# A fused attention and routed low-rank layer on one core: the gates' product in fp32r with remainders, and VectorE instructions put in another order

## The chip, the core and the metric

The kernel runs on one core of a Trainium2 chip. The metric is device time in microseconds (us) of one execution; a kernel's figure is the median of several runs. Five engines work side by side, each through its own instruction stream in order, and wait for each other through semaphores: TensorE (PE; its weight loads are PEld), VectorE (DVE), ScalarE (ACT), GpSimd (POOL) and SyncE (SP, which only issues DMAs here).

## The reference

x has 16 sequences of 256 rows of 128 floats; everything is float32. An attention block with two heads and a norm on either side is followed by a feed-forward block, again between two norms. The feed-forward block picks one of four low-rank experts (ranks 1, 2, 4, 8, together 15) for each row and adds its product, scaled by the softmax weight of that expert, to a dense product.

```python
def attn(x):                                   # (16, 256, 128)
    q, k, v = heads(x @ Wq + bq), heads(x @ Wk + bk), heads(x @ Wv + bv)   # 2 heads of 64
    q, k = rotate_upper_half(q), rotate_upper_half(k)
    p = softmax(q @ k.T / sqrt(64))
    return merge(p @ v) @ Wo + bo

def ffn(x):
    base = x @ W.T
    proj = l2norm(x @ Wp.T + bp)
    lw = softmax(proj @ l2norm(sim) * exp(min(temp, CLAMP)))     # 4 experts
    ret = where(arange(4) == argmax(lw), lw, 0)
    return base + sum_e ret[e] * ((x @ Wd[e].T) @ Wu[e].T)

x = x + layernorm(attn(layernorm(x)))
x = x + layernorm(ffn(layernorm(x)))
```

## The kernel before

The 16 sequences form 8 pairs, numbered 0 to 7 (PAIRS = 8, LAST = 7). A pair is four tiles of 128 rows (PT = 4) and four units (2 sequences x 2 heads). Each engine's program is written out by hand as a prologue (weights are folded), seven passes (`for a in PASSES`, a = 0 to 6) and a hand-ordered ending for pair 7. A pass overlaps four pairs: the attention of pair a, the projections and rotations of pair a+1, the residual and second norm of pair a-1, and the routing and low-rank product of pair a-2 (`done` in the code). So the routing and the low-rank product stand in passes 2 to 6 for pairs 0 to 4, and in the ending for pairs 5, 6 and 7. There is no scheduler and no planner: the order of calls in a pass is the order of each engine's instructions.

The parts that matter here, with the lines that the profile names:

- TensorE in a pass: the transposes of the second unit's probabilities (L1331 into ps_b), `turn_gated` (L1371, transposes pair a-2's gates), `weigh(a, 0)` (L1341 into ps_a), `low_rank` (L1377), `weigh(a, 1)` (L1341 into ps_b), then the last of four fp32r projections (L1298 to L1300), the transposes of the third unit, and `turn_x2` (L1352), which waits for all four residual additions of pair a-1.
- `low_rank` multiplies the transposed gates by the up-projection. The gates of a row lie in one of four lanes of 32 columns, by tile; the up-projection wu_z has one block of 32 rows for each tile, with zeros elsewhere. So two fp32 matmuls of 64 rows and 256 columns, one for two tiles each, add the product into ps_z beside the dense one.
- ScalarE copies the transposed gates out of PSUM (`gated_copy`, L468) behind the copy of the second unit's probabilities (L445).
- VectorE computes the gates (`gates`, L786), the maxima of the scores (`row_max`, L677, one for each unit), the residual additions of pair a-1 (`residual_y`, L697, one for each tile), statistics of pair a+3 (`gap`, `mean`, `variance`, L651 to L661) and much else. The gate and routing steps are called `below_top` (L750), `length` (L746), `keys` and so on.
- GpSimd rotates q and k of pair a+1 in two calls of `rope` in a pass, three instructions each (L279, L282, L285, 128x256), and takes powers of small tiles (L263, L290, L294, L302, L306). The first rope of a pass starts when ScalarE has copied the second projected tile (L425).

## Time and profile before

| what | value |
|---|---|
| median of 3 runs | 148.81 us (148.78 to 148.84) |
| the profiled execution | 148.89 us; its span in the trace 147.1 us, so 1.8 us lie around it |
| granted TensorE clock over the span | 0.992 of full |
| TensorE busy | 133.4 us (91%) in 903 matmul records |
| VectorE busy | 128.9 us (88%) in 567 instructions |
| ScalarE busy | 111.2 us (76%) |
| GpSimd busy | 86.8 us (59%) in 153 instructions |
| DMA | 4.83 MB, a mean of 33 GB/s |

Busy time overlaps between engines, and a high share alone does not say which engine sets the time; for that one follows the chain of work that ended last and, in a pass, what each engine waits for. An fp32 matmul is two records in the trace (two runs over its columns); an fp32r matmul and an fp32 transpose are one. Matmul records overlap, so the cost of one is read from the distance between starts. The same holds for VectorE and ScalarE, whose records overlap by some 0.08 us.

### The profile page before, as it was taken

To read this page: it belongs to the slowest core of one execution; us is meant where nothing else is said; L and a number is where in the kernel's file an instruction comes from. 1 tells how busy PE (TensorE), PEld (TensorE's weight loads), DVE (VectorE), ACT (ScalarE), POOL (GpSimd) and SP (SyncE) were. 2 spreads that over 40 slices of the span, in tenths; PEclk is the share of its full clock that TensorE was granted. 3 is DMA by queue.
4 is the path that set the end of the run, shared out by engine and by line. 5 is a ranking of instruction groups with operands and counts; after the bars stand their busy time and mean duration, and the time that the engine had idled before them with its cause. 6 is when DMAs were issued, how large, how long until landed. Compare 5 with 4: busy or idle time off the path is not lost.

```text
span 147.1 us, 3147 instructions
## 1 busy us (share of the span) xinstructions
PE 133.4 (91%) x903; PEld 109.1 (74%) x903; DVE 128.9 (88%) x567; ACT 111.2 (76%) x376; POOL 86.8 (59%) x153
## 2 busy tenths in 40 slices
PE   0989689999989999999999999999999999997950
PEld 0567467888779878887989698879887987885730
DVE  6878869989797999999999999889988989899953
ACT  3656495886979699979987998799889948855360
POOL 6320905740929495949594958595855493357652
PEclk9999999999999999999999999999999999999996
DMA  2633240000000000200020002000200020000024
GB/s 85 194 102 99 74 136 3 7 0 0 2 4 0 2 0 0 71 4 0 2 71 7 0 0 71 4 0 0 71 7 0 2 71 0 4 0 0 2 71 143
DMA packets 5266, 4.83 MB, mean 33 GB/s; under 512 B 594, under 2 KB 5250, under 8 KB 5250
## 3 DMA queue, kind: packets, MB, share of 16 engines
q1 hardware_dynamic: 5104, 4.51, 9.7%
q8 instruction: 7, 0.11, 0.4%
q10 hardware_dynamic: 146, 0.13, 0.3%
q14 instruction: 9, 0.07, 0.2%
HBM read 2.54 MB, written 2.10 MB: 32 GB/s over the span
## 4 chain that ended last, share of the span: by engine, by line
PE 68%; DVE 19%; ACT 4%; issue 2%; POOL 2%; DMA 2%; POOLq 1%; DVEq 0%; ACTq 0%
PE ps_s L1321 9%; PE ps_a L1341 9%; PE ps_z L1364 5%; PE ps_b L1341 4%; PE ps_c L1341 4%; PE ps_a L1331 4%; PE ps_b L1331 2%; PE ps_s L1352 2%; PE ps_c L1310 2%; PE ps_z L1377 2%; DVE neg_max L677 2%; PE ps_s L1310 2%; PE ps_c L1331 2%; PE ps_b L1291 2%; PE ps_d L1300 2%
## 5 line engine op out<-in xcount | busy, mean ns | idle before, releaser
L439 ACT ACTIVATE probs<-ps_s,neg_max 128x256 f32<-128x256 f32 x60 | 25.2, 484 | 9.7 <-DVE neg_max L677 9.7
L677 DVE TENSOR_REDUCE neg_max<-ps_s 128x2 f32<-128x512 f32 x30 | 20.3, 683 | 2.3 <-PE ps_s L1321 2.3
L697 DVE SCALAR_TENSOR_TENSOR x_all<-y_all,rsy,x_all 128x128 f32<-128x128 f32 x32 | 16.6, 544 | 1.5 <-POOL rsy L294 0.7
L1321 PE MATMUL ps_s<-qk_t 64*128 64x256 f32 x120 | 17.1, 403 | 0.0
L1341 PE MATMUL ps_a<-v_all,probs_t 128*128 128x129 f32 x120 | 16.5, 280 | 0.0
L1341 PEld LDWEIGHTS ps_a<-v_all,probs_t 128*128 128x128 f32 x120 | 14.6, 191 | 2.0 <-issue 2.0
L1321 PEld LDWEIGHTS ps_s<-qk_t 64*128 64x128 f32 x120 | 10.4, 187 | 5.0 <-issue 4.3
L306 POOL TENSOR_TENSOR std<-ve,root 128x4 f32<-128x4 f32 x7 | 7.1, 1013 | 9.1 <-DVE ve L718 9.1
L279 POOL TENSOR_TENSOR turn<-qk,sin_x 128x256 f32<-128x256 f32 x15 | 11.0, 732 | 2.4 <-ACT qk L425 2.3
L282 POOL TENSOR_TENSOR qk<-qk,cos_x 128x256 f32<-128x256 f32 x15 | 11.3, 752 | 1.2
L294 POOL TENSOR_TENSOR rsy<-var_y,power 128x4 f32<-128x4 f32 x6 | 6.1, 1023 | 9.4 <-ACT sq_y L450 9.4
L285 POOL TENSOR_TENSOR qk<-qk,turn 128x256 f32<-128x256 f32 x15 | 10.9, 724 | 1.2
L290 POOL TENSOR_TENSOR inv_norm<-norm,power 128x4 f32<-128x4 f32 x7 | 7.2, 1026 | 7.2 <-DVE norm L746 7.2
L263 POOL TENSOR_TENSOR rs<-ve,power 128x4 f32<-128x4 f32 x7 | 7.1, 1007 | 5.9 <-DVE ve L661 5.9
L445 ACT ACTIVATE probs_t<-ps_a 128x512 f32<-128x512 f32 x15 | 8.9, 596 | 1.3 <-PE ps_a L1331 1.3
L450 ACT ACTIVATE sq_y<-y_all 128x129 f32<-128x129 f32 x32 | 9.5, 303 | 0.4 <-DVE y_all L690 0.4
L1364 PE MATMUL ps_z<-w_z,x_t 128*128 128x190 f32 x48 | 9.5, 325 | 0.0
L1331 PE MATMUL ps_a<-ident,probs 128*128 128x128 f32 x60 | 9.0, 273 | 0.3 <-DVE y_all L690 0.3
L1341 PE MATMUL ps_b<-v_all,probs_t 128*128 128x129 f32 x64 | 9.0, 283 | 0.0
L1341 PEld LDWEIGHTS ps_b<-v_all,probs_t 128*128 128x128 f32 x64 | 7.8, 191 | 1.7 <-issue 1.7
L1341 PE MATMUL ps_c<-v_all,probs_t 128*128 128x129 f32 x64 | 8.6, 276 | 0.2 <-ACT probs_t L445 0.2
L1331 PEld LDWEIGHTS ps_a<-ident,probs 128*128 128x128 f32 x60 | 7.2, 141 | 1.4 <-ACT probs L439 0.5
(341 smaller groups left out, 432.0 us busy)
## 6 DMA issues: line engine op xcount, KB each, us to landing
x_all<-x SPq DMA_DIRECT2D x7, 256.0 KB, 2.7
out<-x_all SPq DMA_DIRECT2D x7, 256.0 KB, 2.2
x_all<-x SPq DMA_DIRECT2D x2, 128.0 KB, 2.7
out<-x_all SPq DMA_DIRECT2D x2, 128.0 KB, 1.7
w_raw<-w_attn ACTq DMA_DIRECT2D x1, 128.0 KB, 2.7
w_raw<-w_attn SPq DMA_DIRECT2D x1, 128.0 KB, 2.8
bo_bp<-vectors SPq DMA_DIRECT2D x1, 80.0 KB, 3.6
ffn_raw<-w_ffn SPq DMA_DIRECT2D x1, 71.5 KB
```

The source lines that it names most:

```text
L279: pool.tensor_tensor(turn[:, b, :, :, :], swapped, sin_x[:, :, :, :, :].rearrange("p t g h i -> p (t g) h i"), ALU.mult).then_inc(rope_mid, 1)
L282: pool.tensor_tensor(spatial, spatial, cos_x[:, :, :, :, :].rearrange("p t g h i -> p (t g) (h i)"), ALU.mult).then_inc(rope_mid, 1)
L285: pool.tensor_tensor(spatial, spatial, turn[:, b, :, :, :].rearrange("p g h i -> p g (h i)"), ALU.add).then_inc(rope_done, 1)
L439: last = act.activation(probs[:, u, j, :], scores_of(n, u)[:, j * T:(j + 1) * T], ACT.Exp, bias=neg_max[:, u, j:j + 1])
L445: act.activation(probs_t[:, u, :, :], unit_of(n, u)[:, :].rearrange("p (a t) -> p a t", a=TILES), ACT.Copy).then_inc(pt_out, 1)
L450: last = act.activation(sq_y[:, t, :], y_all[:, n * PT + t, :], ACT.Square, scale=E ** -0.5, accum_out=var_y[:, t:t + 1])
L677: dve.tensor_reduce(neg_max[:, u, :], scores_of(n, u)[:, :].rearrange("p (j k) -> p j k", j=TILES), AX.X, ALU.max, negate=True).then_inc(m ...
L697: dve.scalar_tensor_tensor(x_all[:, rows(n, t)], y_all[:, n * PT + t, 0:E], rsy[:, t:t + 1], x_all[:, rows(n, t)], ALU.mult, ALU.add).then ...
L1321: last = pe.matmul(scores_of(n, 2 * b + h)[:, j * T:(j + 1) * T], qk_t[r, b, 0, j * P:(j + 1) * P], qk_t[r, b, 1, :], start=True, stop=True)
L1331: last = pe.transpose(unit_of(n, u)[:, i * T + j * P:i * T + (j + 1) * P], probs[:, u, j, i * P:(i + 1) * P], ident[:, :])
L1341: last = pe.matmul(unit_of(n, u)[:, j * VW:(j + 1) * VW], probs_t[:, u, i, j * P:(j + 1) * P], v_all[:, at:at + VW], start=(i == 0), stop= ...
L1364: last = pe.matmul(z_of(n, k)[:, t, :], x2_t[:, 2 * k + t, :], w_z[:, :], start=(t == 0), stop=False, skip_group_check=True)
```

## The change

`low_rank` becomes fp32r. The gates and the up-projection are each split in a value rounded to fp32r and a remainder, and both lie in the 32-column lane of a row's tile: columns 0 to 14 hold the rounded gates, columns 15 to 29 what rounding left. The up-projection's rows are written twice into wu_raw for this. Two new tiles, wz_hi and wz_lo (128 x 4 x 128, fp32r), hold the rounded up-projection under all 30 rows of a lane and its remainder under the first 15. So `low_rank` is four fp32r matmuls of 128 rows and 256 columns where two fp32 matmuls of 64 rows stood. GpSimd builds wz_hi and wz_lo once, at the end of pass 1, with two multiplications of 128x512 by masks of ones. Pair 7 keeps the old way (`end_low_rank`).

VectorE writes the gates twice (`gates`: once rounded, once whole) and subtracts (`gates_low`), for pairs 0 to 6. `gated_ready`, for which `turn_gated` waits, now comes from `gates_low`. In a pass the third unit's `row_max` moves behind `residual_y` of tiles 1 and 2, and `mean` and `variance` of pair a+3 move down, behind the first unit's heads.

```diff
-            pool.tensor_copy(wu_raw[:, :, 0:2], ups[:, :, 0:2].to_broadcast([P, PT, 2]))
...
+            for at in (0, RANK):
+                pool.tensor_copy(wu_raw[:, :, at:at + 2], ups[:, :, 0:2].to_broadcast([P, PT, 2]))
...
+                if a == 1:
+                    pool.wait_ge(post_dve, 3)
+                    pool.tensor_tensor(wz_hi[:, :, :], up_hi[:, :].bitcast(F32).unsqueeze(1).to_broadcast([P, PT, E]),
+                                       block_hi[:, :].unsqueeze(2).to_broadcast([P, PT, E]), ALU.mult)
+                    pool.tensor_tensor(wz_lo[:, :, :], up_lo[:, :].unsqueeze(1).to_broadcast([P, PT, E]),
+                                       block_lo[:, :].unsqueeze(2).to_broadcast([P, PT, E]), ALU.mult).then_inc(wz_ready, 1)
...
+            dve.memset(block_hi[:, :], 0.0)
+            dve.memset(block_lo[:, :], 0.0).then_inc(blocks_zero, 1)
...
+            for t in range(PT):
+                dve.memset(block_hi[LANE * t:LANE * t + 2 * RANK, t:t + 1], 1.0)
+                dve.memset(block_lo[LANE * t:LANE * t + RANK, t:t + 1], 1.0)
...
-                dve.tensor_tensor(gated[:, :, 0:RANK], picked[:, :, :], rank_wide(total), ALU.mult).then_inc(gated_ready, 1)
+                dve.tensor_tensor(gated[:, :, 0:RANK].bitcast(F32R), picked[:, :, :], rank_wide(total), ALU.mult)
+                dve.tensor_tensor(gate[:, :, :], picked[:, :, :], rank_wide(total), ALU.mult).then_inc(gate_link, 1)
+
+            def gates_low(n):
+                dve.wait_ge(gate_link, n + 1)
+                dve.tensor_tensor(gated[:, :, RANK:2 * RANK], gate[:, :, :], gated[:, :, 0:RANK], ALU.subtract).then_inc(gated_ready, 1)
...
-                    for t in range(PT):
-                        rr = slice(LANE * t, LANE * (t + 1))
-                        last = dve.tensor_copy(wu_z[rr, t, :], ps_z0[rr, 0:E])
+                    dve.tensor_copy(up_hi[:, :], ps_z0[:, 0:E]).then_inc(up_link, 1)
+                    for t in range(2):
+                        rr = slice(LANE * t, LANE * t + RANK)
+                        dve.tensor_copy(wu_z[rr, t, :], ps_z0[rr, 0:E])
+                    dve.wait_ge(up_link, 1)
+                    last = dve.tensor_tensor(up_lo[:, :], ps_z0[:, 0:E], up_hi[:, :].bitcast(F32), ALU.subtract)
...
                 if done:
                     gates(a - 2)
-                if has(a + 3):
-                    mean(a + 3)
-                    variance(a + 3)
-                if now:
-                    row_max(a, 2)
                 if last_:
                     residual_y(a - 1, 1)
+                if done:
+                    gates_low(a - 2)
+                if last_:
                     residual_y(a - 1, 2)
                 if now:
+                    row_max(a, 2)
                     row_max(a, 3)
...
                     add_head(a, 0, 1)
+                if has(a + 3):
+                    mean(a + 3)
                 if last_:
                     residual_y(a - 1, 3)
                     stats_2(a - 1, 2)
+                if has(a + 3):
+                    variance(a + 3)
+                if last_:
                     stats_2(a - 1, 3)
...
             gates(LAST - 2)
             add_head(LAST, 2, 0)
+            gates_low(LAST - 2)
             add_head(LAST, 2, 1)
...
             gates(LAST - 1)
             end_length(0)
+            gates_low(LAST - 1)
...
-                    r = slice(2 * k * LANE, 2 * (k + 1) * LANE)
-                    pe.matmul(z_of(n, k)[:, :, RW:ZW], gated_t[r, :], wu_z[r, 2 * k:2 * k + 2, :],
-                              start=False, stop=True, skip_group_check=True).then_inc(z_done, 1)
+                    z = z_of(n, k)[:, :, RW:ZW]
+                    pe.matmul(z, gated_t[:, :], wz_hi[:, 2 * k:2 * k + 2, :], start=False, stop=False, skip_group_check=True)
+                    pe.matmul(z, gated_t[:, :], wz_lo[:, 2 * k:2 * k + 2, :], start=False, stop=True,
+                              skip_group_check=True).then_inc(z_done, 1)
```

Three places show what stands where. First VectorE in the middle of pass 2 (passes 3 and 4 read the same), from the inverse of the softmax sum (`total`) to the fourth unit's maximum, before:

```order
L780 RECIPROCAL total<-total 128x4
L651 TENSOR_TENSOR tmp1<-stats1 128x4
L652 SCALAR_TENSOR_TENSOR tmp1<-stats1 128x4
L786 TENSOR_TENSOR gated<-picked,total 128x4x15
L656 SCALAR_TENSOR_TENSOR mean1<-tmp1,stats1 128x4
L657 SCALAR_TENSOR_TENSOR tmp1<-tmp1 128x4
L661 SCALAR_TENSOR_TENSOR ve1<-tmp1 128x4
L677 TENSOR_REDUCE neg_max<-ps_s0 128x2
L697 SCALAR_TENSOR_TENSOR x_all<-y_all,rsy,x_all 128x128 x2
L677 TENSOR_REDUCE neg_max<-ps_s1 128x2
```

and of the change:

```order
L796 RECIPROCAL total<-total 128x4
L667 TENSOR_TENSOR tmp1<-stats1 128x4
L668 SCALAR_TENSOR_TENSOR tmp1<-stats1 128x4
L802 TENSOR_TENSOR gated<-picked,total 128x4x15
L803 TENSOR_TENSOR gate<-picked,total 128x60
L713 SCALAR_TENSOR_TENSOR x_all<-y_all,rsy,x_all 128x128
L807 TENSOR_TENSOR gated<-gate,gated 128x4x15
L713 SCALAR_TENSOR_TENSOR x_all<-y_all,rsy,x_all 128x128
L693 TENSOR_REDUCE neg_max<-ps_s0 128x2
L693 TENSOR_REDUCE neg_max<-ps_s1 128x2
```

The two residual additions now stand ahead of both maxima, with the subtraction between them; pass 1 has the same order without the gate rows. Second TensorE in pass 2, from `turn_gated` on, before:

```order
L1371 MATMUL ps_d<-ident,gated 128x128
L1341 MATMUL ps_a<-v_all,probs_t 128x129 x4
L1377 MATMUL ps_z<-wu_z,gated_t 128x2x128 x2
L1341 MATMUL ps_b<-v_all,probs_t 128x129 x4
L1298 MATMUL ps_d<-w_up,xn_low 128x512
```

and of the change:

```order
L1401 MATMUL ps_d<-ident,gated 128x128
L1371 MATMUL ps_a<-v_all,probs_t 128x129 x4
L1409 MATMUL ps_z<-wz_hi,gated_t 128x2x128
L1410 MATMUL ps_z<-wz_lo,gated_t 128x2x128
L1409 MATMUL ps_z<-wz_hi,gated_t 128x2x128
L1410 MATMUL ps_z<-wz_lo,gated_t 128x2x128
L1371 MATMUL ps_b<-v_all,probs_t 128x129 x4
```

Nothing moved there; four instructions stand for two. Third GpSimd at the end of pass 1, of the change, with the last two rotation steps ahead and pass 2's first powers behind:

```order
L285 TENSOR_TENSOR qk<-qk,cos_x 128x8x32
L288 TENSOR_TENSOR qk<-qk,turn 128x8x32
L312 TENSOR_TENSOR eps<-ve,eps 128x4
L313 TENSOR_TENSOR least<-ve,tiny 128x4
L377 TENSOR_TENSOR wz_hi<-up_hi,block_hi 128x512
L379 TENSOR_TENSOR wz_lo<-up_lo,block_lo 128x512
L293 TENSOR_TENSOR inv_norm<-norm,power 128x4
L297 TENSOR_TENSOR rsy<-var_y,power 128x4
```

The two rows of wz_hi and wz_lo are new; before, inv_norm followed least at once.

## Rows read from the trace of the kernel before

**Rows 1.** The page, part 4: chain that ended last, share of span by engine.

```profile
PE 68%; DVE 19%; ACT 4%; issue 2%; POOL 2%; DMA 2%; POOLq 1%; DVEq 0%; ACTq 0%
```

**Rows 2.** Timeline of TensorE, pass 4: start, us, engine, line, operation, tiles, count.

```profile
82.85 0.27 PE L1371 MATMUL ps_d<-ident,gated 128*128 128x128 f32 x1
82.95 1.06 PE L1341 MATMUL ps_a<-v_all,probs_t 128*128 128x129 f32 x8
83.94 0.70 PE L1377 MATMUL ps_z<-wu_z,gated_t 64*128 64x256 f32 x4
84.58 1.16 PE L1341 MATMUL ps_b<-v_all,probs_t 128*128 128x129 f32 x8
85.49 0.47 PE L1298 MATMUL ps_d<-w_up,xn_low 128*128 128x512 f32 x1
```

**Rows 3.** Timeline of TensorE, prologue (fp32r, 256 columns) and pass 0.

```profile
18.55 0.36 PE L1448 MATMUL ps_a<-w_up,xn_low 128*128 128x256 f32 x1
18.75 0.28 PE L1449 MATMUL ps_a<-w_up,xn_up 128*128 128x256 f32 x1
18.87 0.28 PE L1450 MATMUL ps_a<-w_low,xn_up 128*128 128x256 f32 x1
...
26.76 1.06 PE L1341 MATMUL ps_b<-v_all,probs_t 128*128 128x129 f32 x8
27.57 0.48 PE L1298 MATMUL ps_d<-w_up,xn_low 128*128 128x512 f32 x1
```

**Rows 4.** Timeline of ScalarE, pass 4: the copy of the transposed gates.

```profile
83.54 0.27 ACT L468 ACTIVATE gated_t<-ps_d 128x128 f32<-128x128 f32 x1
```

**Rows 5.** Timeline of pass 1: TensorE, then GpSimd and VectorE; idle before, releaser.

```profile
41.76 0.60 PE L1331 MATMUL ps_c<-ident,probs 128*128 128x128 f32 x4
42.96 0.66 PE L1352 MATMUL ps_s<-ident,x_all 128*128 128x128 f32 x4 [0.61 <-DVE x_all L697]
...
38.58 0.73 POOL L279 TENSOR_TENSOR turn<-qk,sin_x 128x256 f32<-128x256 f32 x1
...
38.06 0.17 DVE L656 SCALAR_TENSOR_TENSOR mean<-tmp,stats 128x4 f32<-128x4 f32 x1
...
39.43 1.65 DVE L697 SCALAR_TENSOR_TENSOR x_all<-y_all,rsy,x_all 128x128 f32<-128x128 f32 x2
```

**Rows 6.** Timeline of pass 4: VectorE from residual to gates, then GpSimd's first rotation.

```profile
81.24 0.34 DVE L697 SCALAR_TENSOR_TENSOR x_all<-y_all,rsy,x_all 128x128 f32<-128x128 f32 x1
81.50 0.17 DVE L780 RECIPROCAL total<-total 128x4 f32<-128x4 f32 x1
...
81.72 0.21 DVE L786 TENSOR_TENSOR gated<-picked,total 128x60 f32<-128x60 f32 x1
81.85 0.15 DVE L656 SCALAR_TENSOR_TENSOR mean<-tmp,stats 128x4 f32<-128x4 f32 x1
...
82.25 0.73 POOL L279 TENSOR_TENSOR turn<-qk,sin_x 128x256 f32<-128x256 f32 x1 [0.16 <-ACT qk L425]
```

**Rows 7.** Timeline of the turn from pass 1 to pass 2, four engines.

```profile
47.86 0.20 POOL L310 TENSOR_TENSOR least<-ve,tiny 128x4 f32<-128x4 f32 x1
49.39 0.20 DVE L750 TENSOR_TENSOR below<-route,top 128x60 f32<-128x60 f32 x1
50.04 0.68 DVE L677 TENSOR_REDUCE neg_max<-ps_s 128x2 f32<-128x512 f32 x1
52.38 0.41 ACT L429 ACTIVATE v_all<-ps_b 128x256 f32<-128x256 f32 x1
53.23 0.66 PE L1331 MATMUL ps_b<-ident,probs 128*128 128x128 f32 x4
```

**Rows 8.** Group by line on GpSimd: busy us, mean ns of one, idle before.

```profile
L282 POOL TENSOR_TENSOR qk<-qk,cos_x 128x256 f32<-128x256 f32 x15 | 11.3, 752 | 1.2
```

**Rows 9.** Timeline of the ending: VectorE's last gates and TensorE behind them.

```profile
140.50 0.19 DVE L904 TENSOR_TENSOR gated_e<-picked_e,total_e 128x30 f32<-128x30 f32 x1
140.74 0.30 PE L1404 MATMUL ps_c<-ident,gated_e 128*64 128x128 f32 x1 [0.28 <-DVE gated_e L904]
```

More of the change, by code:

```diff
@@ L108, in layer @@
         picked = sb("picked", [P, PT, RANK])
-        gated, gated_t = sb("gated", [P, PT, LANE]), sb("gated_t", [P, P])
+        gate, gated, gated_t = sb("gate", [P, PT, RANK]), sb("gated", [P, PT, LANE]), sb("gated_t", [P, P], F32R)
+        up_hi, up_lo, block_hi, block_lo = sb("up_hi", [P, E], F32R), sb("up_lo", [P, E]), sb("block_hi", [P, PT]), sb("block_lo", [P, PT])
+        wz_hi, wz_lo = sb("wz_hi", [P, PT, E], F32R), sb("wz_lo", [P, PT, E], F32R)
         sq_z, var_z, rsz = sb("sq_z", [P, PT, E]), sb("var_z", [P, PT]), sb("rsz", [P, PT])
@@ L161, in layer @@
         post_mm, post_dve, post_link, ups_ready = sem("post_mm"), sem("post_dve"), sem("post_link"), sem("ups_ready")
+        blocks_zero, up_link, wz_ready, gate_link = sem("blocks_zero"), sem("up_link"), sem("wz_ready"), sem("gate_link")
         link1, var1, pool1, rstd1 = sem("link1"), sem("var1"), sem("pool1"), sem("rstd1")
@@ L343, in _ @@
             ups = ffn_raw[:, E:E + RANK].unsqueeze(1)
-            pool.tensor_copy(wu_raw[:, :, 0:2], ups[:, :, 0:2].to_broadcast([P, PT, 2]))
-            pool.tensor_copy(wu_raw[:, :, 2:4], ups[:, :, 3:8:4].to_broadcast([P, PT, 2]))
-            for _, lo, hi, at in REST:
-                last = pool.tensor_copy(wu_raw[:, :, lo:hi], ups[:, :, at:at + hi - lo].to_broadcast([P, PT, hi - lo]))
+            for at in (0, RANK):
+                pool.tensor_copy(wu_raw[:, :, at:at + 2], ups[:, :, 0:2].to_broadcast([P, PT, 2]))
+                pool.tensor_copy(wu_raw[:, :, at + 2:at + 4], ups[:, :, 3:8:4].to_broadcast([P, PT, 2]))
+                for _, lo, hi, first in REST:
+                    last = pool.tensor_copy(wu_raw[:, :, at + lo:at + hi], ups[:, :, first:first + hi - lo].to_broadcast([P, PT, hi - lo]))
             last.then_inc(ups_ready, 1)
@@ L626, in _ @@
             last.then_inc(dve_consts, 1)
+            dve.wait_ge(blocks_zero, 1)
+            for t in range(PT):
+                dve.memset(block_hi[LANE * t:LANE * t + 2 * RANK, t:t + 1], 1.0)
+                dve.memset(block_lo[LANE * t:LANE * t + RANK, t:t + 1], 1.0)
             dve.wait_ge(iotas, 2)
@@ L1106, in _ @@
                     gates(a - 2)
-                if has(a + 3):
-                    mean(a + 3)
-                    variance(a + 3)
+                if last_:
+                    residual_y(a - 1, 1)
+                if done:
+                    gates_low(a - 2)
+                if last_:
+                    residual_y(a - 1, 2)
                 if now:
                     row_max(a, 2)
-                if last_:
-                    residual_y(a - 1, 1)
-                    residual_y(a - 1, 2)
-                if now:
                     row_max(a, 3)
@@ L1130, in _ @@
                     stats_2(a - 1, 2)
+                if has(a + 3):
+                    variance(a + 3)
+                if last_:
                     stats_2(a - 1, 3)
@@ L1374, in low_rank @@
                 pe.wait_ge(dt_out, n + 1)
+                if n == 0:
+                    pe.wait_ge(wz_ready, 1)
                 for k in range(2):
[L1376 to L1378 removed]
+                    z = z_of(n, k)[:, :, RW:ZW]
+                    pe.matmul(z, gated_t[:, :], wz_hi[:, 2 * k:2 * k + 2, :], start=False, stop=False, skip_group_check=True)
+                    pe.matmul(z, gated_t[:, :], wz_lo[:, 2 * k:2 * k + 2, :], start=False, stop=True,
+                              skip_group_check=True).then_inc(z_done, 1)
             def end_turn_x2(k):
```

## The prediction

> **What bounds the kernel now.** I read the chain that ended last first: 68% of the span is TensorE's and 19% VectorE's [rows 1]. Then TensorE's timeline of a steady pass: in pass 4 the transposition of the gates, the weighing of two units, the low-rank product between them and the next projection follow start on start, with no idle time printed [rows 2]. So in passes 2 to 6 a nanosecond off TensorE's stream is a nanosecond off the time, as long as what it waits for comes early enough. Pass 1 is different: there TensorE sat idle 0.61 us until VectorE had done a residual addition [rows 5]. At the turn into pass 2 and in the ending I look at what has little slack, since the change adds work there [rows 7, 9].
>
> **The low-rank product, passes 2 to 6.** Before, from the start of the first unit's weighing to the projection behind the second's: 85.49 - 82.95 = 2.54 us [rows 2]. In it the product takes 84.58 - 83.94 = 0.64, the first weighing 0.99, the second 0.91. A weighing that has no 64-row product ahead and an fp32r matmul behind took 27.57 - 26.76 = 0.81 [rows 3]. So the two changes between 128 and 64 rows cost some 0.1 us each, and the new product, which uses all 128 rows, has none. An fp32r matmul of 256 columns behind fp32 work takes 18.75 - 18.55 = 0.20 from start to start, the next ones 0.12 each [rows 3]. New: 0.81 + 0.20 + 3 x 0.12 + 0.81 = 2.18, a gain of 0.36. But ScalarE writes the transposed gates until 83.54 + 0.27 = 83.81 [rows 4], and the first matmul would like to start at 82.95 + 0.81 = 83.76 and its weights some 0.1 earlier. That copy follows the second unit's transposes, which TensorE does ahead of all this, so it doesn't come earlier; the copy becomes what the product waits for. I take 0.09 of the gain as lost: 0.27 a pass, with bounds 0.16 (the wake-up and weight load wholly exposed, another 0.1) and 0.36. Five passes: **-1.35** (-0.8 to -1.8). For pairs 5 and 6 the product lies in the ending, where TensorE waits for others, and I count nothing.
>
> **VectorE's order in pass 1.** The two residual additions took 1.65 us together while GpSimd's rotation ran, which had begun at 38.58 [rows 5]; one alone lets the next instruction start 0.26 after its own start, 81.50 - 81.24 [rows 6]. In the new order they take the place of the old mean, 38.06 [rows 5], and start there and at 38.32, so both are through by 38.58. That takes 1.65 - 2 x 0.26 = 1.1 us from VectorE's path to the fourth residual addition, less an estimated 0.2 for the mean, which now stands ahead of it. TensorE was released by that addition at 42.96 [rows 5]; 0.9 earlier is 42.06. Its transposes ahead began at 41.76, and four of them at 0.10 to 0.11 each (82.95 - 82.85 for one [rows 2]) end the block at 42.20. So the wait is gone, 42.96 - 42.20. Gain **-0.75**; at worst 0, if something else in the pass was as late, at best 0.76.
>
> **VectorE's order in passes 2 to 6.** The gates are written at 81.72; a 60-column instruction moves the next by 0.13 [rows 6]. So the second writing starts 0.13 later, the first residual at 0.25, the subtraction at 0.25 + 0.26 = 0.51, that is 82.23 in pass 4, and ends near 82.44. `turn_gated` needs it at 82.85 [rows 2]: hidden with 0.4 to spare. The rotation starts at 82.25 [rows 6], 0.02 later, so the second residual will be held until 82.98 and the third maximum starts only near 83.06. It lasts 0.68 [rows 7] and ends near 83.74, while ScalarE copies the gates until 83.81 [rows 4] and a tile of v behind that, ahead of that unit's exponentials: hidden too. Behind that VectorE is some 0.8 ahead. Cost 0.
>
> **Building wz.** Two GpSimd multiplications of 128x512 now stand behind the guards that ended at 47.86 + 0.20 = 48.06 [rows 7]. The nearest price is 0.75 for 256 columns [rows 8]. 512 cost no less than that and, with a fixed part, a little less than twice, 1.5; I take 1.4 each, so until about 50.86. VectorE's `below` at 49.39 reads two SBUF tiles [rows 7], as the residuals do that took 0.82 each, in step with rotation steps of 0.73, where 0.34 is normal [rows 5, 6]. I read that as: such an instruction is held until GpSimd's current one ends. Then `below` is 1.4 late; GpSimd itself arrives some 0.25 earlier against TensorE, as pass 1 frees VectorE, so 1.15. Behind `below` stands the second unit's maximum (50.04), behind that ScalarE's exponentials and its copy of v, which ended at 52.38 + 0.41 = 52.79 and frees ps_b for the transposes at 53.23 [rows 7]. Slack: 0.44 there, and by my estimate 0.1 before the exponentials, which ScalarE reaches only then. TensorE waits 1.15 - 0.54 = 0.6. The same delay puts the gates' subtraction behind the rotation's start, so `turn_gated` waits another 0.2 (not held) to 0.7 (held). Sum **+1.0**. Lower bound 0.3 (held for no more than the 0.73 that the rows show: 0.73 - 0.54 = 0.2, and a little for `turn_gated`), upper 1.4.
>
> The Trainium skill ("SBUF — State Buffer", section "SBUF: two separate sides") says that VectorE and GpSimd share a pair of ports under an exclusive lock: whichever starts first keeps it for its whole instruction, and a VectorE instruction with two SBUF inputs is blocked fully meanwhile. The residuals' 1.65 us agree with it. By that rule the hold grows with the longer instruction and the term is 1.0; with a hold no longer than any seen, 0.3, which would make the sum 0.7 lower.
>
> **The ending.** Four VectorE instructions are added, each 0.12, in front of work that VectorE does back to back: two for pair 5, ahead of the heads whose end lets TensorE transpose pair 5's gates, and two for pair 6, ahead of the routing of pair 7. TensorE still waited 0.28 for the last gates, at 140.50 + 0.19 [rows 9], so VectorE is the path. 4 x 0.12 = 0.48, less a little for gaps: **+0.4** (0.2 to 0.5).
>
> **What I cost at nothing.** Five more small GpSimd copies in the prologue, before a long wait of GpSimd; ten small VectorE memsets, covered by an instruction on `pos` that waits for GpSimd's own memsets anyway; on VectorE up_hi, up_lo and two copies in place of four copies. If these covers were gone, they would cost the instructions' own time once, under 1 us in all. Pass 0 also changes order: its third maximum comes earlier, but the mean and variance fall beside the second rotation; I take 0, with 0.3 either way.
>
> **Sum.** -1.35 - 0.75 + 1.0 + 0.4 = -0.7. Against the profiled execution's 148.89: 148.19. The median of the runs is 0.08 lower, so **148.1**.
>
> **The rivals.**
> 1. *wz is cheap and the product starts unheld.* For it: no hold over 0.82 us was seen, and GpSimd may be through by the time that matters. -1.8 - 0.75 + 0.3 + 0.3 = -1.95: 146.9.
> 2. *Slower: the subtraction loses the race against the rotation.* Its margin in passes 3 and 4 is 0.02 us (0.51 against 82.25 - 81.72 = 0.53 [rows 6]); passes 5 and 6, without statistics of a further pair, I count as safe. If the rotation starts first, the subtraction is held to 82.98, the transposition of the gates at 82.85 waits 0.3, the second residual is held by the next rotation step as well, to about 83.8, and the third maximum then ends near 84.5, which I estimate at 0.15 more at the fourth unit's transposes. Passes 3 and 4 then lose 0.2 each instead of gaining 0.27: +0.95. Sum +0.25; with wz at its upper bound +0.65. Centre 149.2. The Trainium skill ("SBUF — State Buffer", section "SBUF: two separate sides") gives the ports to whoever starts first, which by that rule makes this rival a matter of those 0.02 us.
> 3. *No change.* The fp32r product gains only 0.05 a pass, since waiting for ScalarE's copy, its own weight loads and the loss of overlap with its neighbours eat the rest: -0.25 - 0.75 + 0.9 + 0.3 = +0.2: 148.9. Against it: fp32r matmuls kept 0.12 in the prologue.
>
> **Chances.** A difference under 0.2% (0.3 us) is about what a measurement of this kernel can't tell from no change. The forecast (147.5 to 148.5) 0.5, rival 1 0.17, rival 2 0.18, rival 3 0.15. So faster by more than 0.3: 0.65 (all of the first two but 0.02); within: 0.17; slower: 0.18. The range 147.0 to 149.2 leaves out half of rival 1's tail and half of rival 2's; the likeliest case alone has 147.5 to 148.5.
>
> **What would show it.** Right: in passes 3 to 6 the four fp32r matmuls start 0.12 apart and the pass is 0.25 to 0.35 shorter; the idle time before `turn_x2` in pass 1 is gone; at the turn to pass 2 `below` or `length` lasts over 1 us, and TensorE idles before the second unit's transposes or `turn_gated`. Wrong: `turn_gated` idles in passes 3 and 4 (rival 2); `below` lasts 0.2 (rival 1); the product starts 0.2 or more after ScalarE's copy (rival 3).

## The result, and the profile after

| | before | changed | ratio, 95% interval |
|---|---|---|---|
| median of six runs each, us | 148.82 (148.78 to 149.34) | 147.14 (146.94 to 147.58) | 0.989 (0.988 to 0.990) |
| profiled execution, us | 148.89 | 147.57 | |

The change is faster by 1.7 us. The forecast was 148.1, faster by 0.7: the sign held, and 147.14 lies inside the range of 147.0 to 149.2 but below the forecast's own 147.5 to 148.5; the size forecast was under half of the one measured. The six runs of the changed kernel also lie in two groups, 146.9 to 147.2 and 147.6. In 23 executions, over all measurings below, 7 were near 147.0 and 16 between 147.4 and 148.2. That four of these first six lie in the faster group is luck: the median of all 23 is 147.58, faster by 1.3. One execution below, of the kernel with the statistics moved from pass 2 on, took 191.72 us at a granted clock of 0.678, where all others had 0.975 to 0.998, and is left out, with the only profile of that kernel.

The steady pass first. Timeline of TensorE in pass 4 of the changed kernel, to be held against [rows 2], and of ScalarE, against [rows 4]:

```profile
82.06 1.06 PE L1371 MATMUL ps_a<-v_all,probs_t 128*128 128x129 f32 x8
82.97 0.38 PE L1409 MATMUL ps_z<-wz_hi,gated_t 128*128 128x256 f32 x1
83.19 0.28 PE L1410 MATMUL ps_z<-wz_lo,gated_t 128*128 128x256 f32 x1
83.31 0.28 PE L1409 MATMUL ps_z<-wz_hi,gated_t 128*128 128x256 f32 x1
83.43 0.28 PE L1410 MATMUL ps_z<-wz_lo,gated_t 128*128 128x256 f32 x1
83.54 1.05 PE L1371 MATMUL ps_b<-v_all,probs_t 128*128 128x129 f32 x8
84.35 0.47 PE L1328 MATMUL ps_d<-w_up,xn_low 128*128 128x512 f32 x1
...
82.65 0.27 ACT L478 ACTIVATE gated_t<-ps_d 128x128 fp32r<-128x128 f32 x1
```

From the first weighing to the projection it is 84.35 - 82.06 = 2.29 us, where it was 2.54. The fp32r matmuls start 0.22 and then 0.12 apart. The first stands 0.91 behind the weighing (0.82 in pass 2 of the same execution, where the copy had been done) and 0.05 behind the end of ScalarE's copy, 82.65 + 0.27 = 82.92: it waits for that copy.

Pass 1, against [rows 5]: TensorE, VectorE's residual additions, GpSimd's rotation.

```profile
41.61 0.60 PE L1361 MATMUL ps_c<-ident,probs 128*128 128x128 f32 x4
42.05 0.60 PE L1382 MATMUL ps_s<-ident,x_all 128*128 128x128 f32 x4
...
37.95 0.61 DVE L713 SCALAR_TENSOR_TENSOR x_all<-y_all,rsy,x_all 128x128 f32<-128x128 f32 x2
...
38.51 0.74 POOL L282 TENSOR_TENSOR turn<-qk,sin_x 128x256 f32<-128x256 f32 x1
```

The two additions stand ahead of the rotation and take 0.61 together instead of 1.65; `turn_x2` follows its neighbour by 0.44, with no idle time printed.

The turn into pass 2, against [rows 7], of this execution, which belongs to the slower group:

```profile
46.81 1.05 POOL L377 TENSOR_TENSOR wz_hi<-up_hi,block_hi 128x512 fp32r<-128x512 f32 x1
47.80 1.05 POOL L379 TENSOR_TENSOR wz_lo<-up_lo,block_lo 128x512 fp32r<-128x512 f32 x1
...
47.92 0.95 DVE L762 TENSOR_TENSOR norm<-norm,least 128x4 f32<-128x4 f32 x1
48.87 0.19 DVE L766 TENSOR_TENSOR below<-route,top 128x60 f32<-128x60 f32 x1
49.51 0.68 DVE L693 TENSOR_REDUCE neg_max<-ps_s 128x2 f32<-128x512 f32 x1
...
52.35 0.63 PE L1361 MATMUL ps_b<-ident,probs 128*128 128x128 f32 x4
53.41 0.33 PE L1401 MATMUL ps_d<-ident,gated 128*128 128x128 f32 x1 [0.43 <-DVE gated L807]
...
52.56 0.72 POOL L282 TENSOR_TENSOR turn<-qk,sin_x 128x256 f32<-128x256 f32 x1 [0.17 <-ACT qk L435]
52.60 0.76 DVE L807 TENSOR_TENSOR gated<-gate,gated 128x60 f32<-128x60 f32 x1
```

The two multiplications start 0.99 apart. While the second runs, `length`, an instruction of four columns, lasts 0.95 (0.15 elsewhere); `below`, behind it, is not held. Then the gates' subtraction starts 0.04 behind the rotation and is held 0.76, and TensorE waits.

In pass 4 the same subtraction starts ahead of the rotation, against [rows 6], VectorE and then GpSimd:

```profile
81.36 0.21 DVE L807 TENSOR_TENSOR gated<-gate,gated 128x60 f32<-128x60 f32 x1
81.50 0.82 DVE L713 SCALAR_TENSOR_TENSOR x_all<-y_all,rsy,x_all 128x128 f32<-128x128 f32 x1
...
81.38 0.78 POOL L282 TENSOR_TENSOR turn<-qk,sin_x 128x256 f32<-128x256 f32 x1 [0.16 <-ACT qk L435]
```

The ending, against [rows 9]: TensorE's waits for pairs 5 and 6, and the last gates.

```profile
128.71 0.30 PE L1401 MATMUL ps_b<-ident,gated 128*128 128x128 f32 x1 [0.17 <-DVE y_all L706]
...
136.12 0.33 PE L1401 MATMUL ps_b<-ident,gated 128*128 128x128 f32 x1 [0.47 <-DVE gated L807]
...
139.17 0.19 DVE L925 TENSOR_TENSOR gated_e<-picked_e,total_e 128x30 f32<-128x30 f32 x1
139.41 0.30 PE L1437 MATMUL ps_c<-ident,gated_e 128*64 128x128 f32 x1
```

In the kernel before, the transpositions for pairs 5 and 6 show no wait; here they wait 0.17 and 0.47 for VectorE, and the last gates' transposition, which had waited 0.28, shows none.

To see where time is gained, the same instruction of TensorE is followed through two profiled executions: its start in one less its start in the kernel before. By how much that difference changes over a stretch is what the stretch gained (-) or lost (+). Pass 1, for instance: the block ahead of `turn_x2` 41.61 - 41.76 = -0.15, `turn_x2` 42.05 - 42.96 = -0.91, so -0.76 by then, and 0.06 to 0.08 more behind it. The stretches: pass 0; pass 1; the turn, up to pass 2's first weighing; pass 2's product, up to its next projection; the rest of passes 2 to 6; the ending, up to the last gates' transposition. The start of the program is left out: from one execution to the next it differs by some tenths, with the wait for the first transfers.

| kernel (one profiled execution, us) | pass 0 | pass 1 | turn | product 2 | rest to 6 | ending | sum |
|---|---|---|---|---|---|---|---|
| changed, 147.57 | -0.15 | -0.84 | +0.71 | -0.37 | -1.07 | +0.38 | -1.34 |
| changed, 147.06 | -0.14 | -0.84 | +0.17 | -0.35 | -1.05 | +0.30 | -1.90 |
| order alone, 147.76 | -0.15 | -0.84 | 0.00 | 0.00 | -0.05 | -0.09 | -1.13 |
| fp32r alone, 149.30 | -0.02 | -0.03 | +0.26 | -0.35 | +0.10 | +0.35 | +0.32 |
| wz early, 147.14 | -0.14 | -0.60 | 0.00 | -0.25 | -1.07 | +0.30 | -1.77 |
| wz early, bias moved, 147.08 | -0.12 | -0.82 | 0.00 | -0.25 | -1.07 | +0.38 | -1.88 |
| and old product in the ending, 146.79 | -0.14 | -0.56 | 0.00 | -0.25 | -1.07 | -0.32 | -2.33 |
| and copies on ScalarE, 146.33 | -0.14 | -0.86 | 0.00 | -0.24 | -1.08 | -0.32 | -2.65 |
| subtraction first, 148.21 | -0.13 | -0.84 | +0.18 | -0.35 | +0.11 | +0.30 | -0.71 |
| subtraction last, 148.95 | -0.13 | -0.84 | +0.94 | -0.36 | +0.12 | +0.30 | +0.04 |
| statistics late, 147.77 | +0.34 | -0.79 | +0.34 | -0.35 | -1.00 | +0.38 | -1.07 |

### The profile page after: what moved, and what is told of

It reads as the page before. It is cut to its first block, busy times and chain, and to the rows that moved or that the text cites. A ratio compares the mean times of both kernels' runs of the same rounds, so it can differ in the third digit from the quotient of the medians.

```text
span 145.8 us, 3179 instructions
## 1 busy us (share of the span) xinstructions
PE 132.0 (91%) x903; PEld 110.4 (76%) x903; DVE 126.7 (87%) x591; ACT 111.3 (76%) x376; POOL 90.4 (62%) x160
## 3 DMA queue, kind: packets, MB, share of 16 engines
HBM read 2.54 MB, written 2.10 MB: 32 GB/s over the span
## 4 chain that ended last, share of the span: by engine, by line
PE 70%; DVE 16%; ACT 4%; issue 3%; POOL 2%; DMA 2%; POOLq 1%; DVEq 0%; ACTq 0%
PE ps_a L1371 9%; PE ps_s L1351 9%; PE ps_z L1394 5%; PE ps_b L1371 5%; PE ps_c L1371 4%; PE ps_a L1361 4%; PE ps_b L1361 3%; PE ps_c L1361 3%; PE ps_s L1340 2%; PE ps_s L1382 2%; PE ps_d L1330 2%; PE ps_d L1328 2%; PE ps_d L1329 2%; PE ps_b L1321 2%; PE ps_c L1340 2%
## 5 line engine op out<-in xcount | busy, mean ns | idle before, releaser
L693 DVE TENSOR_REDUCE neg_max<-ps_s 128x2 f32<-128x512 f32 x30 | 19.7, 679 | 0.6 <-PE ps_s L1351 0.5
L713 DVE SCALAR_TENSOR_TENSOR x_all<-y_all,rsy,x_all 128x128 f32<-128x128 f32 x32 | 12.5, 403 | 1.6 <-POOL rsy L297 0.7
L285 POOL TENSOR_TENSOR qk<-qk,cos_x 128x256 f32<-128x256 f32 x15 | 12.0, 798 | 1.2
L1371 PE MATMUL ps_b<-v_all,probs_t 128*128 128x129 f32 x64 | 8.5, 275 | 0.0
L1371 PEld LDWEIGHTS ps_c<-v_all,probs_t 128*128 128x128 f32 x64 | 7.8, 192 | 0.5 <-ACT probs_t L455 0.5
```

The costliest lines, as they stand in the source:

```text
L285: pool.tensor_tensor(spatial, spatial, cos_x[:, :, :, :, :].rearrange("p t g h i -> p (t g) (h i)"), ALU.mult).then_inc(rope_mid, 1)
L693: dve.tensor_reduce(neg_max[:, u, :], scores_of(n, u)[:, :].rearrange("p (j k) -> p j k", j=TILES), AX.X, ALU.max, negate=True).then_inc(m ...
L713: dve.scalar_tensor_tensor(x_all[:, rows(n, t)], y_all[:, n * PT + t, 0:E], rsy[:, t:t + 1], x_all[:, rows(n, t)], ALU.mult, ALU.add).then ...
L1371: last = pe.matmul(unit_of(n, u)[:, j * VW:(j + 1) * VW], probs_t[:, u, i, j * P:(j + 1) * P], v_all[:, at:at + VW], start=(i == 0), stop= ...
```

## Experiments

Ratios are against the kernel before, run beside each on the same chip (medians 148.88 to 149.00 there). The diffs show calls without their conditions (`if done:` and the like), several to a line; `...` marks a cut.

### The two halves apart

VectorE's order alone, in the kernel before (residual additions ahead of the third maximum, mean and variance behind):

```diff
-mean(a + 3); variance(a + 3); row_max(a, 2); residual_y(a - 1, 1); residual_y(a - 1, 2); row_max(a, 3)
+residual_y(a - 1, 1); residual_y(a - 1, 2); row_max(a, 2); row_max(a, 3)
...
+mean(a + 3)
 residual_y(a - 1, 3); stats_2(a - 1, 2)
+variance(a + 3)
 stats_2(a - 1, 3)
```

> The kernel before with VectorE's new order in the passes alone (residual additions ahead of the third maximum, mean and variance behind it), the product in fp32 as it was. Theory A (terms add up): pass 1 gains 0.76, pass 0 some 0.17, passes 2 to 6 nothing although both residual additions now start ahead of the rotation: 147.9. Rival B (the order is worth something in every pass, and the product less than its 0.25): 147.4 or less. Rival C (the order only makes room for the two new instructions): 148.6 to 148.8.

Measured 147.95, ratio 0.994 (0.993 to 0.995): theory A. Pass 1 gives 0.84, pass 0 0.15, and passes 2 to 6 nothing; nothing is what the prediction had costed for passes 2 to 6.

fp32r alone: the changed kernel with the old order, the subtraction between mean and variance.

```diff
 gates(a - 2)
+mean(a + 3); gates_low(a - 2); variance(a + 3); row_max(a, 2)
 residual_y(a - 1, 1)
-gates_low(a - 2)
 residual_y(a - 1, 2)
-row_max(a, 2)
 row_max(a, 3)
...
-mean(a + 3)
...
-variance(a + 3)
```

> The changed kernel with VectorE's old order in the passes; the subtraction of the gates stands between mean and variance. Theory A (terms add up): product -1.3, wz +0.1 to +0.7, ending +0.4, no gain in passes 0 and 1: 147.9 to 148.4. Rival B (the product needs the new order: with two more instructions ahead of the two held residual additions the fourth unit's maximum comes late and TensorE waits in every pass): 148.8 or more, and idle time before the fourth unit's transposes in passes 2 to 6.

Measured 149.27, ratio 1.002 (1.001 to 1.003): slower than before. The product gained its 0.25 to 0.35 a pass, but the table's "rest" shows it given back: 0.57 in pass 2, 0.24 in pass 5, 0.21 in pass 6. Pass 5, VectorE and then TensorE:

```profile
97.04 0.69 DVE L693 TENSOR_REDUCE neg_max<-ps_s 128x2 f32<-128x512 f32 x1 [0.16 <-PE ps_s L1350]
97.64 1.71 DVE L713 SCALAR_TENSOR_TENSOR x_all<-y_all,rsy,x_all 128x128 f32<-128x128 f32 x2
...
100.85 0.33 DVE L713 SCALAR_TENSOR_TENSOR x_all<-y_all,rsy,x_all 128x128 f32<-128x128 f32 x1
...
100.62 0.60 PE L1360 MATMUL ps_c<-ident,probs 128*128 128x128 f32 x4
101.24 0.66 PE L1381 MATMUL ps_s<-ident,x_all 128*128 128x128 f32 x4
```

and the same in the kernel before:

```profile
97.01 0.69 DVE L677 TENSOR_REDUCE neg_max<-ps_s 128x2 f32<-128x512 f32 x1 [0.55 <-PE ps_s L1321]
...
100.80 0.34 DVE L697 SCALAR_TENSOR_TENSOR x_all<-y_all,rsy,x_all 128x128 f32<-128x128 f32 x1
...
100.82 0.60 PE L1331 MATMUL ps_c<-ident,probs 128*128 128x128 f32 x4
101.26 0.60 PE L1352 MATMUL ps_s<-ident,x_all 128*128 128x128 f32 x4
```

The two additions are held 1.71, the fourth ends at 100.85 + 0.33 = 101.18, and `turn_x2` starts behind it, 0.62 after its neighbour instead of 0.44. So rival B had the time right and the place wrong: TensorE waits for the fourth residual addition, not for the fourth maximum. In passes 3 and 4, where one addition started ahead of the rotation's second step (69.01 against 69.07 in pass 3) and went free, it doesn't wait. The kernel before had this wait just covered, 100.80 + 0.34 = 101.14 against 101.26; a shorter TensorE stream uncovers it, and the new order is what covers it again. VectorE's two added instructions aren't the cause in pass 5: the third maximum waits for its scores in both kernels. In pass 2, where the two additions start 1.0 later than before (54.95 against 53.94), wz's delay is likely to add to it; no run separates the two. The halves alone sum to -1.13 + 0.32 = -0.81 in these executions, together they give -1.34 to -1.90.

### wz built at the end of pass 0

```diff
-if a == 1:
+if a == 0:
     pool.wait_ge(post_dve, 3)
```

> The two multiplications that build wz stand at the end of GpSimd's pass 0 instead of pass 1; GpSimd is idle there from 31.4 to 36.5 us, and from 32.5 on up_hi and up_lo are ready. Theory A (wz costs because it holds VectorE at the turn to pass 2): the length's maximum lasts 0.15 instead of 0.95, the second unit's transposes come 0.1 earlier, the subtraction of pass 2 starts some 0.4 before the rotation, no wait before the transposition of the gates: 146.9 in all executions, none at 147.6. Rival B (wz costs nothing, TensorE's wait in pass 2 has another cause, such as the first use of the new weights): 147.1, the wait before the transposition of the gates stays. A loss instead (147.4 or more) if the early building holds VectorE's work of pass 0.

Measured 147.19 (147.14 to 147.40), ratio 0.989 (0.988 to 0.990). The turn costs 0.00, so the whole +0.71 or +0.17 there was wz. Some 0.1 of it came back at once, as the product of pass 2 gains 0.35 to 0.37 behind that delay and 0.25 without it; net, wz cost some 0.6 or 0.07. But pass 1 gains 0.24 less. VectorE and GpSimd at the end of pass 0:

```profile
33.02 0.64 DVE L969 COPY bias_b<-bo_bp 128x32 f32<-128x32 f32 x1
...
32.58 1.04 POOL L377 TENSOR_TENSOR wz_hi<-up_hi,block_hi 128x512 fp32r<-128x512 f32 x1 [1.23 <-DVE up_lo L955]
```

A copy of 32 columns from SBUF to SBUF was held 0.64; the changed kernel has it at 0.17. It has one input. The Trainium skill ("SBUF — State Buffer", section "SBUF: two separate sides") counts an fp32 SBUF-to-SBUF copy among the VectorE operations that need the shared ports; this row agrees. So the copy was moved as well:

```diff
 elif part == 1:
+    dve.tensor_copy(bias_b[:, 0:PROJ], bo_bp[:, E:E + PROJ])
     dve.wait_ge(post_mm, 1)
...
 elif part == 4:
-    dve.tensor_copy(bias_b[:, 0:PROJ], bo_bp[:, E:E + PROJ])
```

> wz built at the end of pass 0, and the one copy between SBUF tiles that this held there (part of the bias, 0.64 us instead of 0.17) moved ahead of it, to the middle of pass 0. Theory A: the 0.22 that the early building still cost at the scores of pass 1 is gone and nothing of wz is left on the path: 0.2 below the early building beside the same kernel before, a ratio of 0.987. Rival B (the 0.22 came from elsewhere): the scores of pass 1 still come 0.2 late, ratio 0.9885.

147.03 (146.93 to 147.28), ratio 0.987 (0.986 to 0.989): pass 1 is back at -0.82, and nothing of wz is left on the path. The 0.2 between the two kernels shows in the profiles; the intervals of the times overlap. Against the faster group of the changed kernel this is no gain, -1.88 beside -1.90; what it takes away is the lost race of pass 2, where the subtraction now starts 0.02 ahead of the rotation.

### Which of three instructions comes behind the rotation

Subtraction ahead of the second residual addition:

```diff
+gates_low(a - 2)
 residual_y(a - 1, 1)
-gates_low(a - 2)
 residual_y(a - 1, 2)
```

> The changed kernel with the subtraction of the gates ahead of the second residual addition instead of behind it, in every pass. Theory A (one close race in pass 2 makes the two groups of times): the subtraction starts some 0.15 us ahead of the rotation, lasts 0.2, and TensorE no longer waits before the transposition of the gates of pass 2; nothing near 147.7 from that place. What may come instead: the residual addition now starts as the rotation does, and where it loses, the third maximum of pass 2 comes 0.66 later and turn_x2 of that pass waits up to 0.4. So 147.0 to 147.2, or up to 147.5 with the idle time at turn_x2. Rival B (TensorE's wait in pass 2 isn't the lock): the subtraction of pass 2 lasts 0.7 again and the time stays at 147.7.

148.21, ratio 0.995 (0.994 to 0.997), 0.7 above theory A's 147.5 and 0.5 above rival B's 147.7. The subtraction wins, but now the addition starts 0.03 behind the rotation, loses, and takes the next with it (VectorE, GpSimd, TensorE in pass 2):

```profile
52.50 0.22 DVE L807 TENSOR_TENSOR gated<-gate,gated 128x60 f32<-128x60 f32 x1
52.63 1.65 DVE L713 SCALAR_TENSOR_TENSOR x_all<-y_all,rsy,x_all 128x128 f32<-128x128 f32 x2
...
52.60 0.73 POOL L282 TENSOR_TENSOR turn<-qk,sin_x 128x256 f32<-128x256 f32 x1 [0.17 <-ACT qk L435]
...
56.92 0.66 PE L1381 MATMUL ps_s<-ident,x_all 128*128 128x128 f32 x4 [0.28 <-DVE x_all L713]
57.58 0.66 PE L1360 MATMUL ps_a<-ident,probs 128*128 128x128 f32 x4
```

TensorE loses at `turn_x2` and again at the block behind it, 0.7 in pass 2 and 0.4 in pass 4. I had priced only the first of these. In pass 4 the addition is held although its start is recorded 0.02 ahead of the rotation's (VectorE, GpSimd):

```profile
81.62 1.71 DVE L713 SCALAR_TENSOR_TENSOR x_all<-y_all,rsy,x_all 128x128 f32<-128x128 f32 x2
...
81.64 0.74 POOL L282 TENSOR_TENSOR turn<-qk,sin_x 128x256 f32<-128x256 f32 x1 [0.16 <-ACT qk L435]
```

Subtraction behind both additions:

```diff
 residual_y(a - 1, 1)
-gates_low(a - 2)
 residual_y(a - 1, 2)
+gates_low(a - 2)
```

> The changed kernel with the subtraction of the gates behind both residual additions, so that in every pass the rotation has started when its turn comes. Theory A (what is held waits to the end of the rotation's step, and TensorE's transposition of the gates waits with it): passes 2 to 6 lose 0.5 to 1.2 each: 149.7 to 153. Rival B (a late subtraction is hidden, since other work can take the place): within 0.3 of the changed kernel.

148.95 (148.44 to 149.59), ratio 1.001 (0.999 to 1.002): the change's whole gain is gone, though theory A had expected a larger loss, 149.7 or more. The waits of TensorE (us in total, times, longest):

```profile
PE ps_d L1400 <- DVE gated L807: 1.5, 4, 0.6
```

Four waits, not five: in pass 3 all of VectorE's work came early enough. By the starts they cost 0.44 to 0.50 each in passes 4 to 6. Behind such a wait the product gains 0.3 to 0.36 instead of 0.25, since ScalarE is then free when the transposition ends, so a pass loses 0.14 net. This is close to the prediction's rival 2, a little below its price of 0.2 a pass.

### The two groups of times

The changed kernel, timed again:

> The changed kernel once more, unchanged, for the spread of its executions and a second profile. Theory A (one close race): the six executions lie in two groups, 146.9 to 147.2 and 147.6, because in pass 2 the subtraction of the gates and GpSimd's rotation start within 0.04 us of each other; where the subtraction comes second it is held 0.55 us and TensorE waits for it. So the times fall into the same two groups again, 0.5 apart, and a profile of 147.1 would show the subtraction of pass 2 lasting 0.2 where it lasted 0.76, and no idle time before the transposition of the gates; a profile of 147.6 shows it held. Rival B (the spread comes from elsewhere, transfers or the start): a profile of the faster group shows the subtraction of pass 2 held 0.76 all the same.

147.70 (146.98, five from 147.43 to 147.79), ratio 0.991 (0.990 to 0.993): two groups. The profile, at 147.69, has the subtraction at 0.77. Next, the fourth statistics and the gap's two instructions behind the maxima:

```diff
-stats(a + 3, 3)
 sum_exps(a - 2); residual_y(a - 1, 0); invert_sum(a - 2)
-gap(a + 3)
 gates(a - 2)
...
 weights_sum(a, 0)
+stats(a + 3, 3)
...
+gap(a + 3)
 mean(a + 3)
```

> The changed kernel with the fourth of the statistics and the two instructions of their gap (0.33 us of VectorE together) moved in every pass from ahead of the gates to behind the third and fourth maxima, so that the subtraction and both residual additions come 0.3 ahead of the rotation, none of them behind it. wz stays where it was. Theory A (whichever of the three comes behind the rotation's start is held, and the subtraction's hold in pass 2 makes the group near 147.7): the subtraction of pass 2 lasts 0.2, the residual additions 0.35 each in all passes, all executions near 147.0, none near 147.7; a ratio of 0.987 to 0.988. Rival B (the two groups come from the start of the program): two groups again, a ratio near 0.991 as at the second measuring.

147.79, ratio 0.992 (0.990 to 0.993). This doesn't decide it. The subtraction of pass 2 came 0.10 ahead of the rotation and lasted 0.21, but the second addition was still held (0.85, where I had expected 0.35), pass 0 lost 0.49 against the changed kernel, as TensorE waited there for rows that stood behind the moved instructions, and the turn cost 0.34, about half of it now ahead of the scores. Beside it, the changed kernel a third time:

> The changed kernel a third time, beside the one whose statistics stand later. Theory A (one race in pass 2, won or lost): times near 147.0 or near 147.7; a profile near 147.0 shows the subtraction of pass 2 at 0.2, one near 147.7 shows it at 0.76. Rival B (the start of the program decides): the profile's subtraction doesn't go with its time.

147.58, ratio 0.990 (0.989 to 0.992); the profile, at 147.48, has the subtraction at 0.76. So the statistics were moved from pass 2 on only (`if a < 2` where they stood, `if a >= 2` behind the maxima):

> The changed kernel with the fourth statistics and the gap's two instructions behind the maxima from pass 2 on only; passes 0 and 1 stay as they were, since moving them in pass 0 cost 0.35 to 0.48 there. This takes away the close race of pass 2 and nothing else that is on the path. Theory A (the race of pass 2, when lost, makes the difference between the two groups): turn_gated of pass 2 comes 0.1 to 0.2 late instead of 0.67, all executions 146.9 to 147.2, 0.5 below the changed kernel beside it where that loses. Rival B (the start of the program makes the groups): the same median as the changed kernel beside it, within 0.15.

147.2 (147.10, 147.15, 147.25, 147.69), ratio 0.989 (0.988 to 0.991); of this kernel only times are used. And the changed kernel beside it:

> The changed kernel beside the one with the statistics moved from pass 2 on. Theory A: 147.5 to 147.7 with the subtraction of pass 2 at 0.76 in a profile of that time, or near 147.0 with 0.2. Rival B: the profile's subtraction doesn't go with its time.

147.75 (147.65 to 148.16), ratio 0.993 (0.991 to 0.994), the subtraction at 0.77. The median is 0.5 lower without the race, with one execution at 147.69, whose granted clock of 0.975 is the lowest of its kernel (0.987 to 0.992 in the others). The clock doesn't make the two groups of the changed kernel: it was 0.987 to 0.998 in the faster and 0.986 to 0.997 in the slower. Two more executions with a profile each:

> One more look at the changed kernel, for an execution of the group near 147.0, none of which has a profile so far. Theory A: if the time is near 147.0, the subtraction of pass 2 lasts 0.2; if near 147.6, 0.76. Rival B: the subtraction is held 0.76 at 147.0 too, and the time was saved at the start of the program.

> The same look a second time: near 147.0 with a subtraction of 0.2 in pass 2, or near 147.6 with one of 0.76, by theory A; at 147.0 with one of 0.76 by rival B.

147.10 and 147.06, and both show it. The second one, GpSimd, VectorE and TensorE in pass 2:

```profile
52.63 0.85 POOL L282 TENSOR_TENSOR turn<-qk,sin_x 128x256 f32<-128x256 f32 x1 [0.17 <-ACT qk L435]
...
52.67 0.22 DVE L807 TENSOR_TENSOR gated<-gate,gated 128x60 f32<-128x60 f32 x1
...
52.97 0.30 PE L1401 MATMUL ps_d<-ident,gated 128*128 128x128 f32 x1
```

The recorded starts are nearly the same as in the slower group, 0.04 to 0.05 apart with the rotation first. Here the subtraction lasts 0.22 and the rotation's step 0.85; there they last 0.76 and 0.72. So at this distance either may go first, the other is held or lengthened, and the outcome is worth 0.17 against 0.71 at the turn. The six profiles agree with their times. Why one or the other wins stays open: in the trace's nanoseconds the distance is 36 and 39 in the two profiles where the subtraction went free and 40 to 45 in the four where it was held, which an edge near 40 would fit, but a single nanosecond between the two sides doesn't show one.

### The ending, and the best version

wz moved, and for pairs 5 and 6 the old product of two fp32 matmuls; VectorE then has one instruction for their gates, not three, and four copies of the weights, not two:

```diff
 def low_rank(n):
+    if n >= LAST - 2:
+        for k in range(2):
+            r = slice(2 * k * LANE, 2 * (k + 1) * LANE)
+            pe.matmul(z_of(n, k)[:, :, RW:ZW], gated_f[r, :], wu_z[r, 2 * k:2 * k + 2, :], ...)
+        return
...
-for t in range(2):
+for t in range(PT):
     dve.tensor_copy(wu_z[rr, t, :], ps_z0[rr, 0:E])
...
-gates_low(LAST - 2)
-gates_low(LAST - 1)
```

> The kernel with wz moved, and pairs 5 and 6, whose product lies in the ending, take the old product in two fp32 matmuls of 64 rows, without the four instructions that VectorE has more in the ending. Theory A (VectorE is the path of the ending): 0.3 to 0.4 below the kernel with wz moved, and the last transposition of gates comes as early against the weighing as it did before the change. Rival B (the ending loses as much to the longer product as it gains): within 0.1 of it.

146.77, ratio 0.986 (0.984 to 0.987). The ending goes from +0.38 to -0.32, twice what I expected. At the end the last gates' transposition follows its neighbour by 0.30 instead of 0.41 in the changed kernel (before: 140.74 - 140.19 = 0.55), with no wait printed; where the 0.32 against the kernel before come from isn't settled. The copies cost 0.26 in pass 1. Then the statistics late, without and with the old product, whose copies ScalarE now makes from one SBUF copy of VectorE's:

> The kernel with wz moved and the same 0.33 us of statistics behind the maxima. Theory A: the residual additions are held no more, but TensorE doesn't wait for them, so the time is that of the kernel with wz moved, 0.987 of the kernel before within 0.001. Rival B (the held residual addition still costs TensorE something in each pass): 0.3 or more below it.

147.55, ratio 0.990 (0.989 to 0.992): 0.5 worse than wz moved, which neither theory had, all of it in pass 0 (+0.36 against -0.12).

> The same with pairs 5 and 6 on the old product of two fp32 matmuls, and its four copies of the weights done by ScalarE in a gap of pass 0 from one copy that VectorE makes, instead of by VectorE, where they had cost 0.28 at the scores of pass 1. Theory A (terms add up: 0.7 in the ending between the kernels with and without the old product there, none of the 0.28): 0.6 to 0.7 below the kernel before this one, a ratio of 0.983. Rival B (the copies of ScalarE delay the exponentials of pass 1): 0.9855, as with the copies on VectorE.

146.96, ratio 0.987 (0.985 to 0.988): 0.6 below, as the terms say, with pass 0 still lost. With the statistics late from pass 2 on only:

> wz built at the end of pass 0 with the bias copy moved, the old product for pairs 5 and 6 with its weights copied by ScalarE, and the statistics moved from pass 2 on only. Theory A (terms add up): the version with the statistics moved everywhere, less its 0.45 of pass 0: 146.5. Rival B (the 0.45 came from ScalarE's copies, not from the statistics): 146.9 again.

146.52 (146.29 to 147.08), ratio 0.984 (0.982 to 0.985). And with the statistics at their place, the diff against the kernel with wz moved and the old product:

```diff
-for t in range(PT):
-    dve.tensor_copy(wu_z[rr, t, :], ps_z0[rr, 0:E])
+dve.tensor_copy(up_all[:, :], ps_z0[:, 0:E])
...
+for t in range(PT):
+    last = act.activation(wu_z[rr, t, :], up_all[rr, :], ACT.Copy)
```

> The same without moving the statistics. Theory A: 146.5 as well, if the subtraction keeps winning its race of 0.02 us in passes 2 to 4, with single executions some 0.5 above where it doesn't. Rival B (ScalarE's copies cost at pass 1): 146.8 or more, and the scores of pass 1 late by 0.3.

146.39 (146.33 to 146.53), ratio 0.983 (0.982 to 0.985), 1.4 below the changed kernel beside it. It is the lowest median of all, though its interval and that of the version before it overlap. ScalarE's copies lie in its gap, and the subtraction of pass 2 starts only 0.01 ahead of the rotation:

```profile
32.92 1.25 ACT L600 ACTIVATE wu_z<-up_all 15x128 f32<-15x128 f32 x4
34.19 0.84 ACT L450 ACTIVATE probs<-ps_s,neg_max 128x256 f32<-128x256 f32 x2
...
52.10 0.22 DVE L818 TENSOR_TENSOR gated<-gate,gated 128x60 f32<-128x60 f32 x1
...
52.11 0.80 POOL L283 TENSOR_TENSOR turn<-qk,sin_x 128x256 f32<-128x256 f32 x1 [0.15 <-ACT qk L436]
```

## Why the prediction was right in sign and short in size

**The step that failed is "Building wz", +1.0.** It measured +0.71 where the subtraction of pass 2 loses its race and +0.16 to +0.17 where it wins; its lower bound was 0.3. Three parts of it were off. The multiplications were priced at 1.4 each and start 0.99 apart. `below` was to be 1.4 late: instead `length`, behind the first maximum, was held, 0.95 - 0.15 = 0.8. And the second unit's maximum was to be 1.15 late: it moved from 50.04 to 49.51, by 0.53, while TensorE had gained 0.98 by then (its scores ahead of pass 2 start at 46.07 instead of 47.05), so it was 0.45 late; all but 0.1 of that was covered at the transposes, a slack of some 0.35 where 0.54 was priced. The last part, "another 0.2 (not held) to 0.7 (held)" at `turn_gated`, measured 0.05 and 0.56. What was right in it is the mechanism, VectorE held until GpSimd's instruction ends and the subtraction pushed behind the rotation's start; which group an execution falls into is luck.

**Rival 1** came nearer in time, 146.9, and its sign, `below` at 0.2, is in the rows. Half of its reason holds: wz was cheap where the race was won. The other half, a product that starts unheld, doesn't, as the product stands 0.05 behind ScalarE's copy. (Rival 3's sum of +0.2 makes 149.0, not 148.9.)

**The order's 0 for passes 2 to 6 was right and incomplete.** Alone it gains nothing there, but without it the product's gain is given back at `turn_x2` (fp32r alone). The prediction made the gain depend on what TensorE waits for coming early enough, but did not work out what is late next when TensorE's stream gets 0.27 shorter in the old order: it was the fourth residual addition.

**The low-rank product**, -1.35: measured -0.37 - 1.07 = -1.44 at the profiled execution, 0.25 a pass in passes 3 to 6 for the predicted 0.27, held by ScalarE's copy as said. **Pass 1**, -0.75: -0.84. **The race in passes 3 to 6**: won by 0.01 to 0.05 in all six profiles, as worked out; rival 2 hung on those hundredths. **The ending**, +0.4: +0.29 to +0.38. **Pass 0**, 0: -0.15, the order's too.

For the faster group the sum is off by 1.2: 0.83 of it wz, 0.15 pass 0, 0.09 pass 1, the rest the product and the ending. For the slower group it is off by 0.64, of which wz is 0.29 and lies within its bounds, pass 0 0.15, pass 1 and the product 0.09 each.

## What to carry to other kernels

Before a wait or a stretch is priced, ask what is late next once it is gone: a shorter product paid nothing until the work that had just been covered moved too. Where two engines hold each other's instructions, place them by when the other engine starts, with a margin: here a start recorded 0.04 us or more ahead always went free, nearer than that the outcome differed, and pushing one instruction out of the way put the next in its place. One-time work belongs where it holds nothing of the other engine, plain copies included.
